# Layer norm and a graph layer on one core: h1 products ahead of e products

## The chip, the cores and the metric

The kernel runs on 1 core of one Trainium2 chip. The time is device microseconds of one execution; the median of 3 runs of the kernel before is 760.63 us (760.49 to 760.69).

## What is computed

x is 8192 x 128, adj is 8192 x 8192, h is 8192 x 128, all float32:

```
def _layernorm(x, axis=-1, eps=1e-05):
    m = jnp.mean(x, axis=axis, keepdims=True)
    v = jnp.var(x, axis=axis, keepdims=True)
    return (x - m) / jnp.sqrt(v + eps)

hn = jnp.maximum(_layernorm(x), 0.0)
x + (1.0 - 0.1) * (adj @ hn) + 0.1 * h
```

So nearly all the work is one product of 8192 x 8192 by 8192 x 128 at float32 accuracy. adj alone is 256 MB and is read once.

## The kernel before

**Tiling.** The output is made in 16 blocks of 512 rows (`BM`). Within a block the sum over 8192 runs over 64 tiles of 128; the operand that moves through TensorE is a 128 x 512 piece of adj (transposed by the host), the weights are a 128 x 128 tile of the normalised x. adj arrives in units of four tiles (1 MB) in a ring of 8 units, issued by SyncE.

**Two ways to multiply.** Ten of the 64 tiles (`PLAIN`) are multiplied as plain float32 into the PSUM tensor `large`; each such product is two matmul instructions in the profile. The other 54 are split into parts of type float32r, which pass through TensorE in one instruction each, and three products replace one:

- h1 products (`leading_products`, L364): h1 times a1, into PSUM tensor `small`
- e products (`cross_products`, L354): e times d, into `large`
- h2 products (`trailing_products`, L373): h2 times a2, into `small`

The 54 tiles are worked in 18 runs (the code says chunk, `c`) of three (`WIDE`). A run is nine matmuls of 128 x 512, and ahead of some runs (`PLAIN_AHEAD`) stands one plain product (L347).

**Who makes the parts.** For each run ScalarE writes `lead` to PSUM (L465) and a1 to SBUF (L470); VectorE makes d from `lead` and adj (L580) and a piece of a2 (L588); GpSimd makes the rest of a2 (L299) and, in runs 5, 8, 11, 14 and 17 (`POOLED`), two thirds of a1 (L288). d and a2 have two buffers (`SLOTS`), a1 has three (`PARTS`). VectorE may write d of a run when the e products of the run two before are done (`d_used`); a2 is freed by h2 (`a2_used`), which also frees adj's ring for SyncE; a1 is freed by h1 (`a1_used`).

**Order on TensorE.** The order is written out by hand. In block 0 the first tiles are plain products that go along with the layer norm (L338, and the transposes L330), and only runs 12 to 17 are left as split ones, in a loop of their own. Blocks 1 to 15 are one hardware loop over `i`, with 18 runs written out: plain products of the run, e, h1, h2.

**Between two blocks.** `large` and `small` exist once. VectorE takes the finished sum out of `large` with L556 (`add_large`), which waits for the last e products of the block (`d_used`) and then sets `large_taken`; TensorE waits for that at the start of run 0, ahead of its plain product. Then VectorE makes the a2 piece of run 0 (L588) and takes the sum out of `small` with L563 (`add_small`), after the last h2 products (`a2_used`), and sets `out_ready`, for which TensorE waits ahead of the h1 products of run 0. On VectorE's queue the order is L580 of run 0, L556, L588 of run 0, L563, L580 of run 1. After the last block the same is done by L568, L572 and L563, and SyncE stores the block.

Of the kernel before, what the change touches and what calls it, by code (L numbers as in the profile page):

```python
# [54 lines left out]
def first_tile(c):  # L55

    return SPLIT[c * WIDE]


def plains_ahead(c):  # L60

    return range(sum(PLAIN_AHEAD[:c]), sum(PLAIN_AHEAD[:c + 1]))
# [9 lines left out]
def gnn_layer(nc, adj_t, x_t, h_t, out_t):  # L72
# [14 lines left out]
    def chunk(i, c):  # L87

        return (i - 1) * CHUNKS + (CHUNKS - FIRST + c)
# [5 lines left out]
    def pooled(i, c):  # L95

        late = sum(n >= FIRST for n in POOLED)
        return (i - 1) * len(POOLED) + (late + sum(n < c for n in POOLED))

    def unit_landed(i, u):  # L100

        return i * (16 * LAPS) + 16 * (u // RING + 1)

    with ExitStack() as ctx:
# [35 lines left out]
        def rows(g, k):  # L140

            return lead[:, (g + 1) % ROWS * 2 + k // BT, k % BT * F:(k % BT + 1) * F].bitcast(F32)
# [3 lines left out]
        def x_tile(g, k):  # L146

            return room[:, g % X_RING * 2 + k // BT, k % BT * P:(k % BT + 1) * P]

        def unsplit(k):  # L150

            if k in PLAIN:
                return plain_h[:, PLAIN.index(k), :]
            g = k // TILES_G
            return early_h[:, EARLY_AT[g] + SPLIT.index(k) - SPLIT_AT[g], :]
# [164 lines left out]
        @block.tensor  # L320
        def _(pe):
            def turn(g):

                pe.wait_ge(begin_loaded if g == 0 else x_loaded[g], 16)
                if g >= ROWS:
                    pe.wait_ge(h_ready, (g - ROWS + 1) * TILES_G)
                for k in range(TILES_G):
                    if g == 0 and k == TILES_G // 2:
                        pe.wait_ge(x_loaded[0], 16)
                    mm = nc.tensor.transpose(rows(g, k), x_tile(g, k), identity[:, :])  # L330
                    if k % BT == BT - 1:
                        mm.then_inc(rows_ready, 1)

            def early_products(k0, k1):

                for k in range(k0, k1):
                    pe.wait_ge(h_ready, k + 1)
                    mm = nc.tensor.matmul(large[:, :], unsplit(k), adj_sb[:, k % (RING * TILES_U), :],  # L338
                                          start=(k == 0), stop=False)
                    if k % TILES_U == TILES_U - 1:  # L340
                        mm.then_inc(unit_used, 1)

            def plain_product(i, p):

                k = PLAIN[p]
                pe.wait_ge(adj_loaded[k // TILES_U % RING], unit_landed(i, k // TILES_U))
                nc.tensor.matmul(large[:, :], plain_h[:, p, :], adj_sb[:, k % (RING * TILES_U), :],  # L347
                                 start=(p == 0), stop=False)

            def cross_products(i, c):  # L350

                pe.wait_ge(d_ready, chunk(i, c) + 1)
                for t in range(WIDE):
                    mm = nc.tensor.matmul(large[:, :], e_sb[:, c * WIDE + t, :], d_sb[:, c % SLOTS, t, :],  # L354
                                          start=False, stop=(c == CHUNKS - 1 and t == WIDE - 1))
                mm.then_inc(d_used, 1)

            def leading_products(i, c, first):

                pe.wait_ge(a1_ready, chunk(i, c) + 1)  # L360
                for t in reversed(range(WIDE)):
                    if t == 1 and c in POOLED:
                        pe.wait_ge(a1_pool, pooled(i, c) + 1)
                    mm = nc.tensor.matmul(small[:, :], h1_sb[:, c * WIDE + t, :], a1_sb[:, c % PARTS, t, :],  # L364
                                          start=(first and t == WIDE - 1), stop=False)
                mm.then_inc(a1_used, 1)

            def trailing_products(i, c):

                pe.wait_ge(a2_dve, chunk(i, c) + 1)  # L370
                pe.wait_ge(a2_pool, chunk(i, c) + 1)
                for t in range(WIDE):
                    mm = nc.tensor.matmul(small[:, :], h2_sb[:, c * WIDE + t, :], a2_sb[:, c % SLOTS, t, :],  # L373
                                          start=False, stop=(c == CHUNKS - 1 and t == WIDE - 1))
                mm.then_inc(a2_used, 1)

            def warm(count):

                for _ in range(count):
                    nc.tensor.matmul(small[:, 0:P], identity[:, :], identity[:, :], start=True, stop=True)  # L380

            pe.wait_ge(identity_ready, 1)
            warm(4)
            turn(0)
            warm(10)
            pe.wait_ge(adj_loaded[0], 16)
            early_products(0, TILES_U // 2)
            turn(1)
            early_products(TILES_U // 2, TILES_U)
            turn(2)  # L390
            for u in range(1, (PLAIN_FIRST + TILES_U - 1) // TILES_U):
                pe.wait_ge(adj_loaded[u % RING], 16 * (u // RING + 1))
                early_products(u * TILES_U, min((u + 1) * TILES_U, PLAIN_FIRST))
                if u + 2 < GROUPS:
                    turn(u + 2)
            for c in range(FIRST, CHUNKS):
                g = (first_tile(c) + WIDE - 1) // TILES_G
                if c == FIRST or g != (first_tile(c - 1) + WIDE - 1) // TILES_G:
                    pe.wait_ge(h_split, g + 1)
                for p in plains_ahead(c):  # L400
                    if PLAIN[p] >= PLAIN_FIRST:
                        plain_product(0, p)
                cross_products(0, c)
                leading_products(0, c, c == FIRST)
                trailing_products(0, c)
            with pe.Fori(1, BLOCKS) as i:
                for c in range(CHUNKS):
                    if c == 0:
                        pe.wait_ge(large_taken, i)
                    for p in plains_ahead(c):  # L410
                        plain_product(i, p)
                    cross_products(i, c)
                    if c == 0:
                        pe.wait_ge(out_ready, i)
                    leading_products(i, c, c == 0)
                    trailing_products(i, c)

        @block.scalar
# [233 lines left out]
```

## Time and profile before

| | us |
|---|---|
| median of 3 runs | 760.63 |
| the profiled execution | 760.67 |
| its span | 758.9 |
| PE busy | 752.5 |
| PEld (weight loads) busy | 552.0 |
| DVE busy | 736.0 |
| ACT busy | 729.5 |
| POOL busy | 682.8 |

The profile is of one execution. PE is TensorE's matmuls, PEld its weight loads, which run beside matmuls; DVE is VectorE, ACT ScalarE, POOL GpSimd. L12 is line 12 of the kernel. The ends of matmuls are modelled and one overlaps the next, so the distance between two starts tells more than a duration.

### The profile page before, as it was taken

To read this page: it belongs to the slowest core of one execution; us is meant where nothing else is said; L and a number is where in the kernel's file an instruction comes from. 1 tells how busy PE (TensorE), PEld (TensorE's weight loads), DVE (VectorE), ACT (ScalarE), POOL (GpSimd) and SP (SyncE) were. 2 spreads that over 40 slices of the span, in tenths; PEclk is the share of its full clock that TensorE was granted. 3 is DMA by queue.
4 is the path that set the end of the run, shared out by engine and by line. 5 is a ranking of instruction groups with operands and counts; after the bars stand their busy time and mean duration, and the time that the engine had idled before them with its cause. 6 is when DMAs were issued, how large, how long until landed. Compare 5 with 4: busy or idle time off the path is not lost.

```text
span 758.9 us, 11614 instructions
## 1 busy us (share of the span) xinstructions
PE 752.5 (99%) x2968; PEld 552.0 (73%) x2968; DVE 736.0 (97%) x764; ACT 729.5 (96%) x634; POOL 682.8 (90%) x382
## 2 busy tenths in 40 slices
PE   8999999999999999999999999999999999999998
PEld 5547777777777777777777777777777777777776
DVE  5989999999999999999999999999999999999998
ACT  3899999999999999999999999999999999999995
POOL 0149999999999999999999999999999999999996
PEclk9999999999999999999999999999999999999999
DMA  8999999999999999999999999999999999999990
GB/s 355 419 420 421 345 418 354 399 389 361 418 344 423 369 380 400 340 423 354 396 413 348 399 351 422 374 371 407 344 424 355 406 391 353 419 341 409 395 365 25
DMA packets 45225, 285.33 MB, mean 376 GB/s; under 512 B 5152, under 2 KB 5152, under 8 KB 12448
## 3 DMA queue, kind: packets, MB, share of 16 engines
q1 hardware_dynamic: 45072, 285.23, 95.2%
q8 instruction: 3, 0.05, 0.0%
q14 instruction: 6, 0.05, 0.0%
q10 hardware_dynamic: 144, 0.00, 0.0%
HBM read 281.02 MB, written 4.19 MB: 376 GB/s over the span
## 4 chain that ended last, share of the span: by engine, by line
PE 98%; DMA 1%; SPq 0%; DVE 0%; issue 0%; DVEq 0%
PE large L354 25%; PE small L373 25%; PE small L364 25%; PE large L347 17%; PE large L338 4%; DMA room<-x_t 1%; PE lead L330 1%; SPq L220 0%; DVE room L563 0%; SPq L216 0%; SPq L238 0%; SPq L237 0%; DVEq L562 0%
## 5 line engine op out<-in xcount | busy, mean ns | idle before, releaser
L299 POOL TENSOR_TENSOR a_sb<-adj_sb,a_sb 128x1024 fp32r<-128x1024 f32 (+1 forms) x276 | 575.9, 2102 | 20.2 <-PE small L373 12.3
L580 DVE SCALAR_TENSOR_TENSOR d_sb<-lead,adj_sb 128x1536 fp32r<-128x1536 f32 x276 | 483.9, 1753 | 3.7 <-ACT lead L465 3.7
L465 ACT ACTIVATE lead<-adj_sb 128x1536 fp32r<-128x1536 f32 x276 | 396.6, 1437 | 4.6 <-DVE a_sb L588 4.5
L470 ACT ACTIVATE a_sb<-adj_sb 128x1536 fp32r<-128x1536 f32 (+1 forms) x276 | 341.9, 1239 | 0.0
L354 PE MATMUL large<-d_sb,e_sb 128*128 128x512 f32 x828 | 298.0, 468 | 0.0
L373 PE MATMUL small<-a_sb,h_sb 128*128 128x512 f32 x828 | 234.3, 391 | 0.0
L364 PE MATMUL small<-a_sb,h_sb 128*128 128x512 f32 x828 | 234.0, 391 | 0.0
L588 DVE TENSOR_TENSOR a_sb<-adj_sb,lead 128x512 fp32r<-128x512 f32 (+1 forms) x276 | 228.1, 826 | 0.0
L354 PEld LDWEIGHTS large<-d_sb,e_sb 128*128 128x128 f32 x828 | 155.6, 188 | 96.7 <-issue 74.1
L373 PEld LDWEIGHTS small<-a_sb,h_sb 128*128 128x128 f32 x828 | 155.4, 188 | 34.7 <-issue 0.4
L364 PEld LDWEIGHTS small<-a_sb,h_sb 128*128 128x128 f32 x828 | 155.4, 188 | 34.6
L347 PE MATMUL large<-adj_sb,plain_h 128*128 128x512 f32 x306 | 156.1, 591 | 0.0
L288 POOL TENSOR_SCALAR a_sb<-adj_sb 128x1024 fp32r<-128x1024 f32 x77 | 81.1, 1053 | 6.5
L347 PEld LDWEIGHTS large<-adj_sb,plain_h 128*128 128x128 f32 x306 | 57.4, 188 | 12.8 <-issue 0.3
L277 POOL TENSOR_SCALAR e_sb<-e_sb 128x896 fp32r<-128x896 f32 (+2 forms) x8 | 7.3, 911 | 43.4 <-DVE e_sb L550 43.4
L338 PE MATMUL large<-adj_sb,early_h 128*128 128x512 f32 x72 | 32.7, 592 | 0.0
L338 PEld LDWEIGHTS large<-adj_sb,early_h 128*128 128x128 f32 x72 | 13.3, 190 | 14.8 <-issue 12.2
L429 ACT ACTIVATE early_h<-lead,shift,rstd 128x128 f32<-128x128 f32 x54 | 20.8, 466 | 3.1 <-PE large L338 1.6
L489 DVE BATCH_NORM_STATS2 stats<-lead 128x6 f32<-128x128 f32 x64 | 15.3, 283 | 6.5 <-PE lead L330 6.5
L307 POOL TENSOR_TENSOR room<-room 128x512 f32<-128x512 f32 x15 | 19.4, 1296 | 0.0
L563 DVE SCALAR_TENSOR_TENSOR room<-small,room 128x512 f32<-128x512 f32 x16 | 11.1, 691 | 4.0 <-PE small L373 4.0
L556 DVE SCALAR_TENSOR_TENSOR room<-room,large 128x512 f32<-128x512 f32 x15 | 10.3, 687 | 2.1 <-PE large L354 0.5
(31 smaller groups left out, 89.4 us busy)
## 6 DMA issues: line engine op xcount, KB each, us to landing
adj_sb<-adj_t SPq DMA_DIRECT2D x256, 1024.0 KB, 7.2
room<-x_t SPq DMA_DIRECT2D x18, 256.0 KB, 7.4
room<-h_t SPq DMA_DIRECT2D x16, 256.0 KB, 6.4
out_t<-room SPq DMA_DIRECT2D x16, 256.0 KB, 7.1
room<-x_t SPq DMA_DIRECT2D x7, 512.0 KB, 13.4
touch<-adj_t ACTq DMA_DIRECT2D x1, 2.0 KB, 3.2
```

The costliest lines, as they stand in the source:

```text
L288: nc.gpsimd.tensor_scalar(a1_sb[:, c % PARTS, 0:2, :], adj_of(c, 0, 2), BELOW, 1.0, ALU.mult, ALU.mult).then_inc(a1_pool, 1)
L299: nc.gpsimd.tensor_tensor(a2_sb[:, c % SLOTS, t0:WIDE, :], adj_of(c, t0), a1_sb[:, c % PARTS, t0:WIDE, :].bitcast(F32), ALU.subtract).then ...
L338: mm = nc.tensor.matmul(large[:, :], unsplit(k), adj_sb[:, k % (RING * TILES_U), :], start=(k == 0), stop=False)
L347: nc.tensor.matmul(large[:, :], plain_h[:, p, :], adj_sb[:, k % (RING * TILES_U), :], start=(p == 0), stop=False)
L354: mm = nc.tensor.matmul(large[:, :], e_sb[:, c * WIDE + t, :], d_sb[:, c % SLOTS, t, :], start=False, stop=(c == CHUNKS - 1 and t == WIDE ...
L364: mm = nc.tensor.matmul(small[:, :], h1_sb[:, c * WIDE + t, :], a1_sb[:, c % PARTS, t, :], start=(first and t == WIDE - 1), stop=False)
L373: mm = nc.tensor.matmul(small[:, :], h2_sb[:, c * WIDE + t, :], a2_sb[:, c % SLOTS, t, :], start=False, stop=(c == CHUNKS - 1 and t == WID ...
L429: nc.scalar.activation(unsplit(g * TILES_G + k), rows(g, k), ACT.Relu, scale=rstd[:, g % 2, k:k + 1], bias=shift[:, g % 2, k:k + 1]).then_ ...
L465: nc.scalar.activation(lead_of(c), adj_of(c), ACT.Copy, scale=BELOW).then_inc(lead_ready, 1)
L470: nc.scalar.activation(a1_sb[:, c % PARTS, t0:WIDE, :], adj_of(c, t0), ACT.Copy, scale=BELOW).then_inc(a1_ready, 1)
L580: nc.vector.scalar_tensor_tensor(d_sb[:, c % SLOTS, 0:WIDE, :], lead_of(c).bitcast(F32), 1.0 + 1.0 / HALF, adj_of(c), ALU.mult, ALU.subtra ...
L588: nc.vector.tensor_tensor(a2_sb[:, c % SLOTS, 0:t1, :], adj_of(c, 0, t1), lead_of(c, 0, t1).bitcast(F32), ALU.subtract).then_inc(a2_dve, 1)
```

## The change

In each run of blocks 1 to 15 but run 0, TensorE issues the h1 products ahead of the e products. Run 0 of each block and all of block 0 keep the order e, h1, h2. Nothing else is changed: other engines, waits, increments and buffers are the same.

```diff
                     for p in plains_ahead(c):
                         plain_product(i, p)
-                    cross_products(i, c)
                     if c == 0:
+                        cross_products(i, c)
                         pe.wait_ge(out_ready, i)
-                    leading_products(i, c, c == 0)
+                        leading_products(i, c, True)
+                    else:
+                        leading_products(i, c, False)
+                        cross_products(i, c)
                     trailing_products(i, c)
```

## Rows read from the trace of the kernel before

**Rows 1.** The page: busy us (share of span) by engine; group of L347.

```profile
PE 752.5 (99%) x2968; PEld 552.0 (73%) x2968; DVE 736.0 (97%) x764; ACT 729.5 (96%) x634; POOL 682.8 (90%) x382
...
L347 PE MATMUL large<-adj_sb,plain_h 128*128 128x512 f32 x306 | 156.1, 591 | 0.0
```

**Rows 2.** The page: the chain that ended last, shares of the span by line.

```profile
PE large L354 25%; PE small L373 25%; PE small L364 25%; PE large L347 17%; PE large L338 4%; DMA room<-x_t 1%; PE lead L330 1%; SPq L220 0%; DVE room L563 0%; SPq L216 0%; SPq L238 0%; SPq L237 0%; DVEq L562 0%
```

**Rows 3.** Waits of PE, whole span: us in total, times, longest us.

```profile
PE small L380 <- POOL identity L270: 1.5, 1, 1.5
```

**Rows 4.** One block cut out: length, busy us of PE, PEld, DVE, ACT, POOL, clock, DMA.

```profile
250.18:295.97 45.79, 45.79 (x184) 34.17 (x182) 45.17 (x39) 45.47 (x37) 44.04 (x25) 1.00 0.97 382
```

**Rows 5.** Timeline, PE, runs 3 to 6 of block 14: start us, us, engine.

```profile
672.69 0.84 PE L354 MATMUL large<-d_sb,e_sb 128*128 128x512 f32 x3
673.37 0.84 PE L364 MATMUL small<-a_sb,h_sb 128*128 128x512 f32 x3
...
676.29 0.85 PE L364 MATMUL small<-a_sb,h_sb 128*128 128x512 f32 x3
676.98 0.85 PE L373 MATMUL small<-a_sb,h_sb 128*128 128x512 f32 x3
677.67 0.84 PE L354 MATMUL large<-d_sb,e_sb 128*128 128x512 f32 x3
...
679.71 0.62 PE L354 MATMUL large<-d_sb,e_sb 128*128 128x512 f32 x2
```

**Rows 6.** Timeline, runs 6 (ACT) and 8 (others) of block 14.

```profile
675.98 1.48 ACT L470 ACTIVATE a_sb<-adj_sb 128x1536 fp32r<-128x1536 f32 x1
...
682.84 1.06 POOL L288 TENSOR_SCALAR a_sb<-adj_sb 128x1024 fp32r<-128x1024 f32 x1
...
683.25 1.21 DVE L588 TENSOR_TENSOR a_sb<-adj_sb,lead 128x1024 fp32r<-128x1024 f32 x1
...
685.38 0.84 PE L364 MATMUL small<-a_sb,h_sb 128*128 128x512 f32 x3
```

**Rows 7.** Timeline, PE, e products of run 14 of block 14.

```profile
700.12 1.27 PE L354 MATMUL large<-d_sb,e_sb 128*128 128x512 f32 x3
```

**Rows 8.** Timeline, DVE: run 16 of block 14, then the passage to block 15.

```profile
701.49 1.76 DVE L580 SCALAR_TENSOR_TENSOR d_sb<-lead,adj_sb 128x1536 fp32r<-128x1536 f32 x1
...
706.57 1.75 DVE L580 SCALAR_TENSOR_TENSOR d_sb<-lead,adj_sb 128x1536 fp32r<-128x1536 f32 x1
708.47 0.69 DVE L556 SCALAR_TENSOR_TENSOR room<-room,large 128x512 f32<-128x512 f32 x1
...
710.00 0.69 DVE L563 SCALAR_TENSOR_TENSOR room<-small,room 128x512 f32<-128x512 f32 x1 [0.24 <-PE small L373]
```

**Rows 9.** Timeline, DVE and ACT, runs 1 and 3 of block 7.

```profile
345.98 0.68 DVE L588 TENSOR_TENSOR a_sb<-adj_sb,lead 128x512 fp32r<-128x512 f32 x1
...
346.69 1.46 ACT L465 ACTIVATE lead<-adj_sb 128x1536 fp32r<-128x1536 f32 x1 [0.32 <-DVE a_sb L588]
```

**Rows 10.** Timeline, PE and PEld, run 17 of block 14 and run 0 of 15.

```profile
707.59 0.84 PE L354 MATMUL large<-d_sb,e_sb 128*128 128x512 f32 x3
...
709.64 1.02 PE L347 MATMUL large<-adj_sb,plain_h 128*128 128x512 f32 x2
...
711.20 0.85 PE L364 MATMUL small<-a_sb,h_sb 128*128 128x512 f32 x3
...
709.41 0.41 PEld L347 LDWEIGHTS large<-adj_sb,plain_h 128*128 128x128 f32 x2
```

**Rows 11.** Timeline, PE and PEld, the first product of the kernel.

```profile
9.42 0.30 PEld L338 LDWEIGHTS large<-adj_sb,plain_h 128*128 128x128 f32 x2 [1.12 <-DMA adj_sb<-adj_t]
9.42 1.13 PE L338 MATMUL large<-adj_sb,plain_h 128*128 128x512 f32 x2 [0.93 <-DMA adj_sb<-adj_t]
...
10.38 0.59 PE L338 MATMUL large<-adj_sb,early_h 128*128 128x512 f32 x1
```

**Rows 12.** Timeline, DVE, the end of the last block.

```profile
755.67 0.69 DVE L563 SCALAR_TENSOR_TENSOR room<-small,room 128x512 f32<-128x512 f32 x1 [0.65 <-PE small L373]
```

## The prediction

> **What bounds the kernel now.** I read the page's busy shares first, then its chain, then the waits of TensorE, then the stretches block by block, and last the timeline of the passage from one block to the next. Four engines are nearly full: TensorE (PE) 752.5 us of 758.9, VectorE (DVE) 736.0, ScalarE (ACT) 729.5, GpSimd (POOL) 682.8 [rows 1]. The chain says which of them sets the end: 25% + 25% + 25% + 17% + 4% of the span is matmuls, one behind the other [rows 2]. TensorE's matmuls have three entries in the list of waits, of which the longest is the first, 1.5 us on the identity tile at the very start; the other two are on first loads [rows 3]. A block takes 45.79 us, and PE is busy for all of it, at a granted clock of 1.00 (its upper level, 2.4 GHz); DVE is busy 45.17, ACT 45.47, POOL 44.04. I cut out four blocks; the other three are alike [rows 4]. So nothing that is off TensorE can make the kernel faster, and whatever makes TensorE wait for the first time goes straight into the end. The question is only whether the new order makes it wait.
>
> **What the order itself costs.** Nothing is added or removed: the same three h1 products (L364), three e products (L354), their two waits and two increments are issued in each run, in another order. Groups of three follow each other at 0.68 to 0.69 us wherever they write: e to h1 (`large` to `small`) 672.69 to 673.37, h1 to h2 (`small` to `small`) 676.29 to 676.98, h2 to e (`small` to `large`) 676.98 to 677.67 [rows 5]. So a change of the PSUM tensor between groups costs nothing that these rows show, and I put the swap as such at 0; its bound is in the second rival. Each group keeps its length; e moves 0.68 us later in each run but the first of a block, h1 moves 0.68 earlier.
>
> **h1 earlier: does it wait?** h1 needs ACT's copy (`a1_ready`) and, in five runs a block, POOL's part (`a1_pool`). Over the 18 runs of one block I took the distance from the writer's end to h1's start. ACT's shortest is in run 6: L470 is done at 675.98 + 1.48 = 677.46, h1 starts at 680.39 (0.68 behind e at 679.71), and would start at 679.71: 2.25 us are left [rows 5, 6]. POOL's shortest is in run 8: L288 is done at 682.84 + 1.06 = 683.90, h1 is at 685.38 and would be at 684.70: 0.80 are left [rows 6]. Neither waits. a1 is freed 0.68 earlier, which helps nobody: ACT shows no wait on it.
>
> **e later, inside a block.** e's own wait (`d_ready`) gets 0.68 us more room. What is late is `d_used`, on which DVE's L580 two runs later waits. The tightest is run 16: e of run 14 ends at 700.12 + 1.27 = 701.39 and L580 starts at 701.49, 0.10 behind it; with e done at 702.07 it starts some 0.6 to 0.7 later, and with it DVE's queue behind it (a2 of run 16, d of run 17, d of run 0) [rows 7, 8]. That hurts only what reads DVE's results. The d group comes no more than 0.68 later, exactly as its reader e does. The a2 product of DVE (L588) has at least 1.6 us before h2 (run 8: done at 683.25 + 1.21 = 684.46, h2 one step of 0.68 behind h1, at 686.06) and keeps 0.9 [rows 6]. ACT's L465 two runs on waits for a2; ACT has about 0.3 us of idle in a block (45.47 of 45.79), mostly before its lead part of run 3, 0.32 behind DVE's a2 of run 1 [rows 4, 9]; pushed by 0.3 or 0.4 around the block's end it is still 2 us ahead of h1. So I cost the inside of a block at 0. The cover is these 0.8 to 2.3 us of lead; if it were gone, see the first rival.
>
> **e later at the end of a block: here it bites.** In run 0 TensorE may not write `large` before DVE has taken the last block's sum out of it: L556 waits for the last e product of run 17, and then the plain product of run 0 waits for `large_taken`. In the timeline the e group of run 17 is at 707.59 and ends at 707.59 + 0.84 = 708.43; L556 starts at 708.47, 0.04 behind it, so it is released by it, takes 0.69 and is done at 709.16; the first plain product is at 709.64, its weights at 709.41 [rows 8, 10]. The h1 and h2 groups, 2 x 0.68, stood between the e group and that product and hid the 0.69 of L556; 0.48 us were left over. Now only h2 stands there:
> the e group of run 17 starts at 708.27 and ends at 709.11; L556 starts at 709.15 (DVE is free for it: L580 of run 0 started at 706.57 and took 1.75, and pushed by 0.68 at most it ends by 709.00); L556 is done at 709.84, which is already 0.20 behind the old start of the plain product.
>
> What comes on top is the way from L556's end to a running product, which the trace of before does not show, since nobody waits there. From below: 0.03 us, as ACT starts behind DVE's a2 (345.98 + 0.68 = 346.66, L465 at 346.69) [rows 9]. From above: the weights started 0.25 behind L556's end without any wait, and a plain product that really was waited for, at 9.42, has two parts that last to 10.38 (0.96) where two steps take 0.86, so 0.10 more for weights that lay exposed: 0.35 together [rows 10, 11]. Between them: two waits stand in a row here (`large_taken`, then `adj_loaded`). DVE's L563, with more waits behind the one on h2, starts 0.21 behind h2's end (h2 starts 2 x 0.68 behind e, at 708.95, and ends 0.84 later at 709.79; L563 at 710.00), L556, whose last wait is the one on e, 0.04 [rows 8, 10]. I take 0.12 and the 0.10 of the exposed weights: 0.22. The product then starts at 710.06 and the stall is 0.42 us a block; by the ends it is 0.23 or 0.55.
>
> Here a rule can be weighed. The row first: at 9.42 the weight load and the product start together, after the data had landed, and the load was not done before [rows 11]. The Trainium skill, "TensorE: Matmul & The Clock Gate", section "Step-by-step: what each phase is for", says that the 64-deep reorder window pulls weight loads ahead of matmuls in flight. By that rule the load would be done during the wait and the stall would be 0.10 smaller, 1.4 us over the kernel; by the row it is not, as the wait stands ahead of the load.
>
> Who is late next behind the stall: L588 of run 0 follows L556 and L563 follows that, 710.36 instead of 710.00, done at 711.05. h1 of run 0 waits for it (`out_ready`) but stood at 711.20 and now stands at 711.62 [rows 8, 10]. d of run 1 is 0.36 late where its reader is 0.42 late. ACT's L465 of run 2 waits for the later L588 and then has 0.4 us more per block to catch up. So the whole block moves by the stall, and no second wait follows.
>
> **How often.** Runs of block 0 are not changed, so the passage 0 to 1 is as before; changed are those from block 1 to 2 up to 14 to 15: 14. 14 x 0.42 = 5.9 us (3.2 or 7.7 by the ends). In the tail L572 (the last sum taken from `large`) follows the last e product, and was done 0.65 us before L563 started at 755.67, so at 755.02 [rows 12]. It moves 0.68 with e, to 755.70, and L563, which the last h2 released, waits for it instead: with 0.04 to 0.2 for the handover 755.74 to 755.90, 0.1 to 0.2 us later. I take 0.2.
> Sum: 5.9 + 0.2 = 6.1 us on the profiled execution's own 760.67: 766.8. That execution is 0.04 above the median of the runs, 760.63, so the median should be 766.7.
>
> **The rivals.**
> (1) *Waits inside the block as well.* If the delay of d pushes ACT and POOL so far that an h1 or h2 group waits too, the cost grows. For it: every engine is over 96% full in a block [rows 4]. Against it: the leads above, and that a stalled block gives each of the others 0.42 us more. One more wait of 0.2 in a block is 15 x 0.2 = 3 us: 770.
> (2) *Not slower: the product stream gets denser.* A plain product is now followed by h1, which writes another PSUM tensor, instead of by e, which writes the same. Two e groups with a plain product between (672.69 to 677.67, 4.98 us for two runs) against two without (677.67 to 679.71, 2.04 for one) give 0.90 for the plain product, where its two parts step by 0.43 (the pair takes 1.02, one 0.59): 0.04 lost beside each plain product, 10 in a block, 0.4 us a block, 6 us in all [rows 1, 5, 10]. If the shared tensor made that loss, the new order would give all of it back and the time would be 766.7 - 6 = 760.7; from three quarters of it on the kernel would be within 0.2% of before. Against it: in a run with a plain product the later groups, h1 to h2 and h2 to e, step by 0.69 instead of 0.68 as well, and h1 and h2 share no tensor with the plain product [rows 5]. And `large` is still taken late.
> (3) *The stall is only a fraction.* If L556 could start before the modelled end of the e group, or the product right behind it, the stall would be some 0.15: 14 x 0.15 = 2.1, 762.8. The 0.04 between the group's end and L556 in the row is against it.
> That the change doesn't do what it says is excluded by its text: the two calls are exchanged under a condition on `c`.
>
> **The numbers.** Forecast, 763.9 to 769.0 (the ends of the handover, 3.2 + 0.1 and 7.7 + 0.3, with a little for waits that I cost at 0): 80%. Rival 1, above 769.0: 8%. Rival 3, 762.2 to 763.9: 4%. Rival 2, below 762.2: 8%, of which 6 within 0.2% (759.1 to 762.2, about what a measurement of this kernel can tell from no change) and 2 faster. The likeliest is 766.7; the range of 8 in 10 is 763.9 to 769.0. Faster 0.02, same 0.06, slower 0.92.
>
> **What would show it.** In the profile after, TensorE has a new wait of 0.3 to 0.6 us ahead of the plain product L347, or of its weights, 14 times, released by DVE L556, and no other; the blocks are 46.1 to 46.35 us apart; L556 starts 0.04 behind the e group; DVE's and ACT's busy time a block is unchanged; the steps of the groups are 0.68. I am wrong if the block period is unchanged, if the wait is at other products (h2's L373, say), or if the steps differ after a plain product.

## The result, and the profile after

The changed kernel takes 766.44 us (median of 6 runs, 766.13 to 766.69), the kernel before 760.59 (6 runs, 760.35 to 760.69) in the same comparison: ratio 1.0078, 95% interval 1.0068 to 1.0089, so slower by 0.8%, clear of no change. Forecast were 766.7 and a range of 763.9 to 769.0. The profiled execution took 766.13 us, with a span of 764.3.

TensorE's list of waits, which had no entry inside the blocks before [rows 3], has one now (who waits for whom: us in total, times, longest us):

```profile
PE large L347 <- DVE room L559: 2.5, 14, 0.2
PE small L380 <- POOL identity L270: 1.5, 1, 1.5
PE lead L330 <- DMA room<-x_t: 0.7, 2, 0.5
PE large L338 <- DMA adj_sb<-adj_t: 0.5, 1, 0.5
```

L559 is L556 of before; the changed kernel is three lines longer. It is the forecast wait, at the forecast place, 14 times. Only 0.18 us of each stands in the list, since the list counts from the modelled end of the matmul before. The timeline of the passage from block 14 to 15 shows it whole (start us, us; PE, then PEld, then DVE):

```profile
712.58 0.84 PE L364 MATMUL small<-a_sb,h_sb 128*128 128x512 f32 x3
713.26 0.84 PE L354 MATMUL large<-d_sb,e_sb 128*128 128x512 f32 x3
713.94 0.84 PE L373 MATMUL small<-a_sb,h_sb 128*128 128x512 f32 x3
714.96 1.12 PE L347 MATMUL large<-adj_sb,plain_h 128*128 128x512 f32 x2 [0.18 <-DVE room L559]
...
714.95 0.30 PEld L347 LDWEIGHTS large<-adj_sb,plain_h 128*128 128x128 f32 x2 [0.59 <-issue]
...
712.24 1.75 DVE L583 SCALAR_TENSOR_TENSOR d_sb<-lead,adj_sb 128x1536 fp32r<-128x1536 f32 x1
714.14 0.69 DVE L559 SCALAR_TENSOR_TENSOR room<-room,large 128x512 f32<-128x512 f32 x1 [0.15 <-PE large L354]
714.74 0.68 DVE L591 TENSOR_TENSOR a_sb<-adj_sb,lead 128x512 fp32r<-128x512 f32 x1
715.34 0.68 DVE L566 SCALAR_TENSOR_TENSOR room<-small,room 128x512 f32<-128x512 f32 x1
```

The last e group ends at 713.26 + 0.84 = 714.10, L559 starts 0.04 behind it as before [rows 8, 10], ends at 714.83, the weights follow 0.12 later and the plain product 0.01 after them. Without a wait the product would have stood 0.69 behind the start of h2, at 714.63: it is 0.33 late. Its pair takes 1.12 instead of 1.02 [rows 10], so another 0.10 goes between its two parts. Together the passage costs 0.43 us. A block cut out from one last e product to the next (length, busy us of PE, PEld, DVE, ACT, POOL, clock, DMA share, GB/s):

```profile
528.91:575.11 46.20, 46.02 (x183) 34.11 (x182) 45.09 (x39) 45.80 (x37) 44.11 (x25) 1.00 0.96 377
```

46.20 us instead of 45.79 [rows 4]. Over the 13 periods from the last e group of block 1 (at 112.61, before at 112.37) to that of block 14 (713.26, before 707.59 [rows 10]) the means are 46.204 and 45.786: 0.42 us a block, and 14 x 0.42 = 5.9 us, where the medians differ by 5.85. The profiled executions differ by 0.4 us less (5.46), as the first loads of this one landed earlier: the wait at L338 is 0.5 us, and was 0.93 [rows 11]; the sum is taken out of `large` between blocks 0 and 1, where nothing was changed, at 67.29 instead of 67.70.

### The profile page after: what moved, and what is told of

Same layout as the page of the kernel before. It is cut to its first block, busy times and chain, and to the rows that moved or that the text cites. A ratio compares the mean times of both kernels' runs of the same rounds, so it can differ in the third digit from the quotient of the medians.

```text
span 764.3 us, 11614 instructions
## 1 busy us (share of the span) xinstructions
PE 755.8 (99%) x2968; PEld 551.0 (72%) x2968; DVE 734.1 (96%) x764; ACT 734.4 (96%) x634; POOL 683.9 (89%) x382
## 4 chain that ended last, share of the span: by engine, by line
PE 96%; DVE 1%; DMA 1%; issue 0%; SPq 0%; DVEq 0%
PE small L364 25%; PE large L354 25%; PE small L373 23%; PE large L347 18%; PE large L338 4%; DMA room<-x_t 1%; DVE room L559 1%; PE lead L330 1%; SPq L220 0%; DVE room L575 0%; DVE room L566 0%; SPq L216 0%; SPq L238 0%; SPq L237 0%; DVEq L574 0%
## 5 line engine op out<-in xcount | busy, mean ns | idle before, releaser
L364 PE MATMUL small<-a_sb,h_sb 128*128 128x512 f32 x828 | 290.1, 459 | 0.0
L354 PE MATMUL large<-d_sb,e_sb 128*128 128x512 f32 x828 | 241.7, 400 | 0.0
L373 PE MATMUL small<-a_sb,h_sb 128*128 128x512 f32 x828 | 234.2, 391 | 0.0
L364 PEld LDWEIGHTS small<-a_sb,h_sb 128*128 128x128 f32 x828 | 155.6, 188 | 89.2 <-issue 54.3
L354 PEld LDWEIGHTS large<-d_sb,e_sb 128*128 128x128 f32 x828 | 155.5, 188 | 42.0 <-issue 9.1
L347 PE MATMUL large<-adj_sb,plain_h 128*128 128x512 f32 x306 | 157.5, 596 | 2.5 <-DVE room L559 2.5
L347 PEld LDWEIGHTS large<-adj_sb,plain_h 128*128 128x128 f32 x306 | 56.3, 188 | 19.9 <-issue 8.7
L338 PE MATMUL large<-adj_sb,early_h 128*128 128x512 f32 x72 | 32.7, 592 | 0.0
L338 PEld LDWEIGHTS large<-adj_sb,early_h 128*128 128x128 f32 x72 | 13.3, 190 | 14.8 <-issue 11.5
L559 DVE SCALAR_TENSOR_TENSOR room<-room,large 128x512 f32<-128x512 f32 x15 | 10.3, 686 | 2.2 <-PE large L354 2.2
L330 PEld LDWEIGHTS lead<-identity,room 128*128 128x128 f32 x64 | 8.1, 151 | 4.9 <-issue 2.7
```

## The experiments

All are changes of TensorE's order in blocks 1 to 15, but two that change the handover. The first four ran on one chip beside the kernel before (760.50 us), the other four on another chip, again beside the kernel before (760.36). "Run 17 put back", "The two waits exchanged", "Half of `large` taken" and "Runs 14 to 17 put back" are edits of the changed kernel, the others of the kernel before.

### Run 17 put back

```diff
+                    elif c == CHUNKS - 1:
+                        cross_products(i, c)
+                        leading_products(i, c, False)
                     else:
                         leading_products(i, c, False)
                         cross_products(i, c)
```

> The changed kernel, with run 17 of each block put back to e, h1, h2; runs 1 to 16 keep h1 ahead of e. The theory (the stall of 0.43 us stands only in the passage between blocks, because L556/L559 takes the sum out of `large` behind the last e group): all of the loss goes, the block period is back at 45.79 us and the time is that of before, 760.6 (within 0.3). The rival that waits inside the block cost something: the loss stays in part, 762 or more. The rival that the product stream itself gets denser with h1 behind a plain product, and the stall hides it: below 760, down to 755, as the stall of 14 x 0.43 is gone and the gain stays.

Measured: 762.78 us (8 runs, 762.37 to 763.20), ratio 1.0028 (1.0018 to 1.0039). So 3.6 of the 5.85 us go and 2.3 stay. The time that the theory gave, 760.6, is missed. The time of the first rival (762 or more) is met, but not its cause: TensorE's list of waits has no entry inside the blocks. The timeline of the last runs of block 14 shows where the rest is (PE, then DVE, from run 14 to the passage):

```profile
703.52 0.85 PE L354 MATMUL large<-d_sb,e_sb 128*128 128x512 f32 x3
...
709.89 0.84 PE L354 MATMUL large<-d_sb,e_sb 128*128 128x512 f32 x3
...
711.25 0.84 PE L373 MATMUL small<-a_sb,h_sb 128*128 128x512 f32 x3
712.02 1.12 PE L347 MATMUL large<-adj_sb,plain_h 128*128 128x512 f32 x2
...
704.48 1.76 DVE L586 SCALAR_TENSOR_TENSOR d_sb<-lead,adj_sb 128x1536 fp32r<-128x1536 f32 x1 [0.30 <-PE large L354]
706.15 0.68 DVE L594 TENSOR_TENSOR a_sb<-adj_sb,lead 128x512 fp32r<-128x512 f32 x1
706.75 1.75 DVE L586 SCALAR_TENSOR_TENSOR d_sb<-lead,adj_sb 128x1536 fp32r<-128x1536 f32 x1
708.42 1.21 DVE L594 TENSOR_TENSOR a_sb<-adj_sb,lead 128x1024 fp32r<-128x1024 f32 x1
709.54 1.75 DVE L586 SCALAR_TENSOR_TENSOR d_sb<-lead,adj_sb 128x1536 fp32r<-128x1536 f32 x1
711.21 0.68 DVE L562 SCALAR_TENSOR_TENSOR room<-room,large 128x512 f32<-128x512 f32 x1
```

The reading of `large` (L562 here) no longer stands 0.04 behind the last e group (709.89 + 0.84 = 710.73) but 0.48. It starts where the d product of run 0 lets it, and the row above it shows no gap; the queue has none back to 704.48, where d of run 16 waited for the e group of run 14 (703.52 + 0.85 = 704.37). So there is a second way to the same stall: e of run 14 moved by 0.68, 0.11 of handover, 6.73 us of VectorE's queue, the reading. The plain product is 0.08 late (711.25 + 0.69 = 711.94 against 712.02) and its pair 0.10 longer: 0.18 a block, 14 x 0.18 = 2.5 us, where the median lost 2.3 (the profiled execution, 763.20, is the longest of the eight).

### Run 17 alone

```diff
+                    if c == CHUNKS - 1:
+                        leading_products(i, c, False)
+                        cross_products(i, c)
+                    else:
+                        (order of before)
```

> The kernel before, with h1 ahead of e in run 17 of each block alone. The theory: the whole loss comes from this one exchange, so the time is that of the changed kernel, 766.4 (765.9 to 766.9), period 46.20 us. The rival that the inside of the block takes a part: between 761 and 765.

Measured: 766.64 us (5 runs, 766.50 to 766.78), ratio 1.0080 (1.0066 to 1.0093). This one exchange gives as much as all 17. With the run above: 6.1 us for one way, 2.3 for the other, 5.85 for both at once. They do not add, since both end at the start of one instruction and only the later counts.

### The two waits exchanged

```diff
                     if c == 0:
+                        pe.wait_ge(adj_loaded[0], unit_landed(i, 0))
                         pe.wait_ge(large_taken, i)
-                    for p in plains_ahead(c):
-                        plain_product(i, p)
+                        nc.tensor.matmul(large[:, :], plain_h[:, 0, :], adj_sb[:, 0, :], start=True, stop=False)
+                    else:
+                        for p in plains_ahead(c):
+                            plain_product(i, p)
```

> The changed kernel, with TensorE's two waits ahead of the plain product of run 0 exchanged: first the one on adj's unit (long landed), then the one on `large_taken`. In the changed kernel the weights start 0.12 us behind the end of the sum's reading. If this 0.12 is the second wait that is worked through behind the released one, it falls to about 0.04 and the time to 766.4 - 14 x 0.08 = 765.3. If 0.12 is the plain latency from VectorE to TensorE, it stays at 766.4.

Measured: 766.25 us (5 runs, 765.08 to 766.43), ratio 1.0068 (1.0054 to 1.0082); the interval of the changed kernel, 1.0068 to 1.0089, overlaps it, and 765.3 was not reached by the median. Two of the five executions took 765.08 and 765.29, but the kernel before has such shorter ones too (759.25 and 759.29 among 17 with a median of 760.36), so they do not speak for the order of the waits. The same passage (PE, PEld, DVE):

```profile
715.04 1.10 PE L411 MATMUL large<-adj_sb,plain_h 128*128 128x512 f32 x2 [0.19 <-DVE room L562]
...
715.01 0.30 PEld L411 LDWEIGHTS large<-adj_sb,plain_h 128*128 128x128 f32 x2 [0.59 <-issue]
...
714.21 0.69 DVE L562 SCALAR_TENSOR_TENSOR room<-room,large 128x512 f32<-128x512 f32 x1 [0.15 <-PE large L354]
```

The weights start 0.11 behind the reading instead of 0.12, the product 0.14 behind it instead of 0.13, and the pair takes 1.10. From the end of the reading to the end of the pair it is 0.14 + 1.10 instead of 0.13 + 1.12, the same within 0.01. So the 0.12 is not the second wait being worked through; the order of the waits is worth nothing here.

### Half of `large` taken

```diff
-                nc.vector.scalar_tensor_tensor(base_sb, base_sb, ALPHA, large[:, :],
+                nc.vector.scalar_tensor_tensor(base_sb[:, 0:BM // 2], base_sb[:, 0:BM // 2], ALPHA,
+                                               large[:, 0:BM // 2],
```

> The changed kernel, with VectorE's reading of `large` between two blocks cut to half its columns (256 of 512; the sum of the other half is left out of the output). The theory: its 0.69 us stand wholly on the path from the last e group to the plain product of run 0. VectorE takes some 0.27 us less for 256 columns less (1753 ns for 1536 against 678 ns for 512 give about 1.05 ns a column), so the stall falls from 0.43 to 0.16 and the time to 766.4 - 14 x 0.27 = 762.6. The rival that TensorE waits there for something else (the unit of adj, VectorE's queue): 766 or more.

Measured: 762.77 us (8 runs, 761.63 to 763.02), ratio 1.0026 (1.0016 to 1.0037), expected 762.6. This kernel leaves the sum of the other 256 columns out of the output. The reading of 256 columns:

```profile
711.03 0.42 DVE L559 SCALAR_TENSOR_TENSOR room<-room,large 128x256 f32<-128x256 f32 x1 [0.15 <-PE large L354]
...
711.58 1.12 PE L347 MATMUL large<-adj_sb,plain_h 128*128 128x512 f32 x2
```

0.42 us instead of 0.69, which by 14 x 0.27 would take 3.8 us off the loss; 3.6 are seen (from 5.85 to 2.27). So the reading stands on the path, with all of its length but a few hundredths of a microsecond.

### Runs 14 to 17 put back

```diff
-                    elif c == CHUNKS - 1:
+                    elif c >= CHUNKS - 4:
                         cross_products(i, c)
                         leading_products(i, c, False)
```

(The minus line is that of the first experiment.)

> As the run with run 17 put back, but with runs 14, 15, 16 and 17 all in the old order; 1 to 13 keep h1 ahead of e. That run kept 2.3 us of loss; in its trace the reading of `large` is 0.48 us behind the last e group and follows VectorE's d product of run 0 at once, and that queue starts 0.11 us behind the e group of run 14. New theory: the second way to the same stall is e of run 14, then VectorE's queue from d of run 16 to the reading of `large` (6.7 us without a gap); with run 14 back it goes, and the time is 760.6 (up to 760.9, as a push of d in run 12 or 13 is worked off by 0.25 us of room). Rival: the 2.3 us come from the inside of the block (h1 groups that wait for a1, or a slower stream in the exchanged order): 762.3 or more, since 13 of 16 exchanged runs remain.

Measured: 760.61 us (11 runs, 760.23 to 760.78), ratio 1.0004 (0.9995 to 1.0013). All of the loss is gone with 13 exchanged runs left in each block. One of the remaining exchanges still delays d once in each of the 15 blocks, and that costs nothing:

```profile
DVE d_sb L586 <- PE large L354: 8.7, 15, 0.6
```

In the trace the reading starts at 708.63, 0.09 behind the last e group (707.70 + 0.84 = 708.54), and the product stands in its old place behind h2:

```profile
707.70 0.84 PE L354 MATMUL large<-d_sb,e_sb 128*128 128x512 f32 x3
...
709.05 0.84 PE L373 MATMUL small<-a_sb,h_sb 128*128 128x512 f32 x3
709.74 1.02 PE L347 MATMUL large<-adj_sb,plain_h 128*128 128x512 f32 x2
...
708.63 0.68 DVE L562 SCALAR_TENSOR_TENSOR room<-room,large 128x512 f32<-128x512 f32 x1
```

### Run 14 alone

```diff
+                    if c == CHUNKS - 4:
+                        leading_products(i, c, False)
+                        cross_products(i, c)
+                    else:
+                        (order of before)
```

> The kernel before, with the exchange in run 14 of each block alone. The new theory: this one exchange, three runs ahead of the passage, moves d of run 16 by about 0.6 us and with it the reading of `large`, and gives all of the remainder: 762.8 (period 45.97). Rival, inside of the block: 1 of 16 exchanges, so 760.6 to 760.8.

Measured: 762.66 us (7 runs, 761.59 to 762.89), ratio 1.0031 (1.0019 to 1.0042). One exchange three runs ahead of the passage gives all that 16 exchanges without run 17 gave. In its DVE queue d of run 16 waits 0.74 us for the e group and the five rows behind it up to the reading follow without a gap:

```profile
704.11 1.76 DVE L584 SCALAR_TENSOR_TENSOR d_sb<-lead,adj_sb 128x1536 fp32r<-128x1536 f32 x1 [0.74 <-PE large L354]
...
710.84 0.68 DVE L560 SCALAR_TENSOR_TENSOR room<-room,large 128x512 f32<-128x512 f32 x1
```

From 704.11 to 710.84 it is 6.73 us again.

### e behind h2 in run 17

```diff
+                    if c == CHUNKS - 1:
+                        leading_products(i, c, False)
+                        trailing_products(i, c)
+                        cross_products(i, c)
+                        continue
                     (order of before)
```

> The kernel before, with run 17 in the order h1, h2, e. Twice the suspected move: now nothing stands between the last e group and the plain product of run 0. The theory: e is 1.36 us later than before instead of 0.68, so the stall is 0.43 + 0.68 = 1.11 us a block, 14 times, and 0.8 in the tail: 760.6 + 15.5 + 0.8 = 776.9 (776.3 to 777.5). Rival, the loss has nothing to do with how much stands behind the e group: about 766.6 as with the single exchange.

Measured: 776.79 us (4 runs, 776.55 to 776.93), expected 776.9; ratio 1.0219 (1.0203 to 1.0234). Twice the move costs about one group (0.68 us) more than the single one: the blocks are 46.88 us apart, with the single one 46.22:

```profile
723.12 0.84 PE L354 MATMUL large<-d_sb,e_sb 128*128 128x512 f32 x3
724.82 1.12 PE L347 MATMUL large<-adj_sb,plain_h 128*128 128x512 f32 x2 [0.86 <-DVE room L561]
...
723.99 0.69 DVE L561 SCALAR_TENSOR_TENSOR room<-room,large 128x512 f32<-128x512 f32 x1 [1.52 <-PE large L354]
```

Here nothing covers, and the way is bare: 723.12 + 0.84 + 0.03 + 0.69 + 0.14 = 724.82.

### e behind h2 in runs 1 to 16

```diff
+                    if 0 < c < CHUNKS - 1:
+                        leading_products(i, c, False)
+                        trailing_products(i, c)
+                        cross_products(i, c)
+                        continue
                     (order of before)
```

> The kernel before, with the order h1, h2, e in runs 1 to 16 (0 and 17 keep e, h1, h2): twice the move inside the block, none at its last run. The new theory, the way over run 14 and VectorE's queue: a move of 0.68 gave a stall of 0.18 a block, a move of 1.36 gives 0.18 + 0.68 = 0.86, 14 times: 760.6 + 12 = 772.6, with the reading of `large` released by d of run 0 and no other wait of TensorE. Rival: VectorE's and GpSimd's a2 come too late for h2, which is now 0.68 us earlier (leads of 0.67 to 1.6 us before): new waits at L373 inside the block, and a time of its own above 774.

Measured: 787.97 us (4 runs, 787.64 to 788.13), ratio 1.0366 (1.0350 to 1.0381). The passage is as forecast, the rest as the rival said. At the passage (PE, DVE):

```profile
734.26 0.84 PE L373 MATMUL small<-a_sb,h_sb 128*128 128x512 f32 x3
735.73 1.12 PE L347 MATMUL large<-adj_sb,plain_h 128*128 128x512 f32 x2 [0.62 <-DVE room L561]
...
733.25 1.75 DVE L585 SCALAR_TENSOR_TENSOR d_sb<-lead,adj_sb 128x1536 fp32r<-128x1536 f32 x1
734.92 0.68 DVE L561 SCALAR_TENSOR_TENSOR room<-room,large 128x512 f32<-128x512 f32 x1
```

The product is 735.73 - 734.26 - 0.69 = 0.78 late and its pair 0.10 longer: 0.88, forecast 0.86. That is 12.3 of the 27.6 us. The other 15 us, 1 us a block, are waits of h2 for its a2 inside the block. The list of waits has them as follows (the first row is of the weight loads, the second of the matmuls behind them; they overlap and are not to be added):

```profile
PEld small L373 <- DVE a_sb L593: 13.2, 30, 0.7
...
PE small L373 <- POOL a_sb L299: 4.0, 15, 0.3
```

In block 14, PE:

```profile
704.03 0.84 PE L364 MATMUL small<-a_sb,h_sb 128*128 128x512 f32 x3
705.16 0.94 PE L373 MATMUL small<-a_sb,h_sb 128*128 128x512 f32 x3 [0.29 <-POOL a_sb L299]
705.93 0.85 PE L354 MATMUL large<-d_sb,e_sb 128*128 128x512 f32 x3
```

This h2 group is 0.45 late (705.16 - 704.03 - 0.68) and 0.08 to 0.10 longer; a second one at 710.47 is 0.25 late and as much longer, and two more (720.52 and 723.52) are only longer, by 0.07 and 0.09. Together that is the 1 us of this block.

In this order h2 is 0.68 earlier and d 1.36 later. The lead that made the inside free in the changed kernel is used up by this move.

## Why the prediction was right, and where its steps were thin

- **TensorE is the bound, and any wait of it goes into the end** [rows 1 to 4]: borne out. 0.42 us more a block, and the time is that times 14.
- **The order itself costs 0, and the stream gets no denser** [rows 5]: borne out by the run with 14 to 17 put back: 13 of 16 exchanged runs remain and the time is that of before within 0.13%. Seven plain products in these 13 runs have h1 behind them, which by the second rival would have given back 7 x 0.04 x 15 = 4.2 us. With that it falls (its 6 us were also counted too high: run 0 keeps its order, so 9 plain products of a block and not 10 were exchanged, 5.4 us); the 0.04 us beside each plain product do not hang on which PSUM tensor follows.
- **h1 does not wait**: right. No wait of h1's matmuls stands in the list of the changed kernel. Its weight loads have an entry that names ACT, though (first row; the second is of before):

```profile
PEld small L364 <- ACT a_sb L473: 10.6, 44, 0.2
...
PEld large L354 <- issue: 74.1, 308, 0.3
```

It is no new wait: with the two other entries of this kind, L364 <- issue (54.3, 226 times) and L354 <- issue (9.1, 38 times), it makes 74.0 us and 308 times, which is what the group behind a plain product had before. Only the line that stands there has changed.
- **The stall at the passage, 0.42 us, 14 times**: the rows give 0.43 at the product and 0.42 in the period. Its terms: e group end to reading 0.04 (as taken), reading 0.69 (as taken; cutting it to 0.42 took 3.6 us away), handover 0.12 to the weights, 0.10 for exposed weights (as taken, the pair 1.12 for 1.02, but between the two parts of the product and not ahead of its start, which is 0.33 late and not 0.42). The size of the handover was right, its reason was not: I put it down to the second wait in the row, and exchanging the waits left it. As far as its reason goes, that 0.12 came out is luck. That leaves it as the way from VectorE to TensorE's weight load; no run took it apart further.
- **The way to a running product, "which the trace of before does not show, since nobody waits there"**: wrong. The passage from block 0 to block 1 of the kernel before shows it (PE, PEld, DVE):

```profile
66.39 0.84 PE L354 MATMUL large<-d_sb,e_sb 128*128 128x512 f32 x3
68.52 1.12 PE L347 MATMUL large<-adj_sb,plain_h 128*128 128x512 f32 x2
...
68.52 0.30 PEld L347 LDWEIGHTS large<-adj_sb,plain_h 128*128 128x128 f32 x2 [0.35 <-issue]
...
67.70 0.68 DVE L556 SCALAR_TENSOR_TENSOR room<-room,large 128x512 f32<-128x512 f32 x1
```

The reading ends at 67.70 + 0.68 = 68.38, weights and product follow 0.14 behind, and the pair takes 1.12: the handover and the exposed weights could have been read off instead of being put between 0.03 and 0.35. The list of waits has no matmul entry for it, because it counts from modelled ends. The same rows show the second way as well: the reading stands 0.47 behind the end of the e group (66.39 + 0.84 = 67.23), held by VectorE's queue and not by e (d of run 0 starts at 66.04, 1.66 ahead of it, as in the run with run 17 put back: 709.54 and 711.21).
- **Exposed weights**: the weight load starts at 714.95 and the product at 714.96, so it was not pulled ahead of the wait. The Trainium skill, "TensorE: Matmul & The Clock Gate", "Step-by-step: what each phase is for", says that weight loads are pulled ahead of matmuls in flight. Taken as the prediction took it, for a load behind a wait too, the stall would have been 0.10 shorter; the measurement decides for the row. Where no wait was open the trace agrees with the page: before, the weights of the same product started at 709.41, 0.23 ahead of it [rows 10].
- **The tail, 0.1 to 0.2 us**: too large. L566 follows the last h1 group by 761.13 - 758.78 = 2.35 us, where before it was 755.67 - 753.38 = 2.29 behind the group at the same place (the e group then): 0.06. The handover within VectorE was 0.03 us:

```profile
758.78 0.84 PE L364 MATMUL small<-a_sb,h_sb 128*128 128x512 f32 x3
...
760.41 0.69 DVE L575 TENSOR_TENSOR room<-large,room 128x512 f32<-128x512 f32 x1 [0.85 <-PE large L354]
761.13 0.69 DVE L566 SCALAR_TENSOR_TENSOR room<-small,room 128x512 f32<-128x512 f32 x1
```

- **The inside of the block costs 0**: right for the changed kernel, but by luck: only because the larger way hid the other. I followed the push of d through VectorE's queue to L580 of run 0, which ends by 709.00, ahead of L556 at 709.15, and stopped there. The same number says that without the move of run 17 L556 would start near 708.9 instead of 708.47. That is 0.43 later, and only 0.25 of it is free (a move of 0.68 made a stall of 0.43), which leaves the 0.18 that were found. That is why I expected 760.6 from putting run 17 back, and 762.78 was measured. The cover that I named, leads of 0.8 to 2.3 us of h1 and h2, held for the waits inside, where none appeared; it did not cover the reading of `large`, which stands in the same queue. One of the signs did not come true either: ACT's busy time a block was to stay and is 45.80 us instead of 45.47, with 37 instructions as before. No run looked into that, and TensorE waits for none of it.

The first rival (waits inside the block) shows only in the kernel with e behind h2 there; the third (a stall of 0.15) is excluded by the rows of the passage.

## What to carry to other kernels

An accumulator that exists once has its reading between the last product into it and the first of the next round, and what hides the reading is the work for other accumulators between these two: count it, 2 x 0.68 us here, before moving any of it. A passage that already stalls somewhere in the trace, as that of the first block does here, has the price of the handover. Where a move delays several instructions, follow each to the next full engine's first wait and compare where they arrive: ways that end at one instruction do not add, so undoing the longest gives back only its lead over the second. And a cost of nothing is to be written with what hides it, as that can be the stall itself.

## What was not expected of the hardware

A float32 product whose weights waited with it loses 0.08 to 0.10 us between its two parts (the pair takes 1.10 to 1.12 us instead of 1.02), at every stalled passage of all the kernels, that from block 0 to 1 of the kernel before among them; a float32r group that had to wait in the last experiment is longer by the same 0.10 (705.16, 0.94 us for three instead of 0.84). Exchanging the order of two waits ahead of it, one of them long fulfilled, changed the passage by 0.01 us.
